# A fifth query buffer in a matrix's padding, and a PSUM copy on another engine

## The edit

A fifth buffer for a pair of heads' queries is laid into the columns NP to ND (64 wide) of the count matrix, in two DMAs whose rows are 64 columns long; the five buffers are used in turn over chunks and pairs, so that the padding holds one pair in five of the seven chunks. The next chunk's first pair is loaded within a chunk, ahead of its third round of slots; the other three stay behind the next chunk's first three slots. The copy of a chunk's sums moves from VectorE to ScalarE, ahead of the seventh exponential of the next chunk. GpSimd clears the padding in the last chunk.

```diff
+        NQS = HEADS // 2 + 1
+        PADS = ND - NP
+        pads = m.at[0:KM, 0:2 * CW // PADS, NP:ND].rearrange("k (z r) n -> k z r n", z=2)
...
+        SUMS_AT = 6
...
-                sp.dma_start(q[0:rows, heads, :], qs[0:rows, heads, ds(c * CW, CW)]).then_inc(q_loaded[h], 16)
+                t = c * HP + h
+                slot = t % NQS
+                if t >= NQS:
+                    hold(sp, scored, PB * ((t - NQS) // HP + 1) - (HP - 1) + (t - NQS) % HP, m.passed)
+                src = qs[0:rows, heads, ds(c * CW, CW)]
+                if slot < HP:
+                    sp.dma_start(q[0:rows, 2 * slot:2 * slot + 2, :], src).then_inc(q_loaded[slot], 16)
+                else:
+                    for z in range(2):
+                        sp.dma_start(pads[:, z], src[:, z].rearrange("k (r n) -> k r n", n=PADS)).then_inc(q_loaded[slot], 16)
...
                 if c:
                     store_rows_of(c - 1)
                     load_rows(c)
+                if c + 1 < NC:
+                    load_queries(c + 1, 0)
                 with sp.Fori(2, NDG) as g:
...
-                for h in range(HP):
-                    hold(sp, scored, PB * (c + 1) - (HP - 1) + h, m.passed)
+                for h in range(1, HP):
                     load_queries(c + 1, h)
...
+                if c == NC - 1:
+                    pool.wait_ge(scored, NC * PB)
+                    pool.memset(m.at[:, :, NP:ND], 0.0)
...
-            def scores(n, i, h):
+            def scores(n, i, h, slot):
...
-                    last = nc.tensor.matmul(m.bank[2 * (n % NS) + z][:, 0:CW], k[i][:, 2 * h + z, :],
-                                            q[:, 2 * h + z, :], start=True, stop=True)
+                    to = m.bank[2 * (n % NS) + z][:, 0:CW]
+                    if slot < HP:
+                        last = nc.tensor.matmul(to, k[i][:, 2 * h + z, :], q[:, 2 * slot + z, :], start=True, stop=True)
+                    else:
+                        last = nc.tensor.matmul(to.rearrange("p (r n) -> p r n", n=PADS), k[i][:, 2 * h + z, :], pads[:, z],
+                                                start=True, stop=True)
...
+            def take_sums(c):
+                act.wait_ge(summed, PB // 2 * (c + 1) + S0)
+                act.wait_ge(out_free, c + 1)
+                nc.scalar.activation(acc[:, :, :], m.ps[:, 2 * NS:2 * NS + 2, 0:CW], ACT.Copy).then_inc(acc_ready, 1)
+
             for n in range(NC * PB):
+                if n % PB == SUMS_AT and n > PB:
+                    take_sums(n // PB - 1)
...
+            take_sums(NC - 1)
...
-            def take_sums(c):
-                v.wait_ge(summed, PB // 2 * (c + 1) + S0)
-                v.wait_ge(out_free, c + 1)
-                v.tensor_copy(acc[:, :, :], m.ps[:, 2 * NS:2 * NS + 2, 0:CW]).then_inc(acc_ready, 1)
...
                 weights(c + 1, 0)
-                take_sums(c)
                 weights(c + 1, 1, range(1))
                 weigh_rows(c)
```

More of the change, by code:

```diff
@@ L1525, in attend @@
         neg = more[:, :, :].rearrange("p z n -> p (z n)").bitcast(BF16)[0:3 * HEADS, 0:ND]
-        q_loaded = [ctx.enter_context(nc.semaphore(f"att_q{i}")) for i in range(HEADS // 2)]
+        q_loaded = [ctx.enter_context(nc.semaphore(f"att_q{i}")) for i in range(NQS)]
         slot_loaded = [ctx.enter_context(nc.semaphore(f"att_slot{i}")) for i in range(DG)]
@@ L1653, in chunk @@
                     for h in range(HP):
+                        t = c * HP + h
                         if i == 0:
-                            pe.wait_ge(q_loaded[h], 16 * (c + 1))
-                        scores((c * SB + i) * HP + h, i % DG, h)
+                            pe.wait_ge(q_loaded[t % NQS], (16 if t % NQS < HP else 32) * (t // NQS + 1))
+                        scores((c * SB + i) * HP + h, i % DG, h, t % NQS)
                         if h % 2 == 0:
@@ L1780, in _ @@
             rest(NC - 1)
-            take_sums(NC - 1)
             weigh_rows(NC - 1)
```

## What the kernel has to compute

```python
Q = jax.nn.relu(x @ query_kernel + query_bias)[row]
K = jax.nn.relu(x @ key_kernel + key_bias)[col]
V = (x @ kernel)[col]
att = jnp.sum(Qh * Kh, axis=-1)                 # per edge and head
alpha = segment_softmax(att, row, num_nodes)
out = jax.ops.segment_sum(Vh * alpha[:, :, None], row, num_segments=num_nodes)
x = _layernorm(x + out.reshape(num_nodes, UNITS) + bias)
```

## The kernel as it stood

| | us |
|---|---|
| median of 3 runs | 2293.35 (2290.33 to 2294.26) |
| the profiled execution's own time | 2294.91 |
| its span in the trace | 2293.2 |
| TensorE busy in the span | 1988.8 (87%) |
| VectorE busy | 1824.2 (80%) |
| ScalarE busy | 1396.5 (61%) |
| GpSimd busy | 539.7 (24%) |

### Profiler output for the unedited kernel

How to read it: one execution, slowest core, us unless ns; L and a number is a source line. 1 busy time by engine, 2 the same in 40 slices (tenths; PEclk the granted TensorE clock), 3 DMA queues, 4 the chain that set the end, 5 groups by cost and what they waited for, 6 DMA issues and landing times. The chain is left out here.

```text
span 2293.2 us, 39801 instructions
## 1 busy us (share of the span) xinstructions
PE 1988.8 (87%) x12771; PEld 921.8 (40%) x12772; DVE 1824.2 (80%) x2668; ACT 1396.5 (61%) x2005; POOL 539.7 (24%) x488
## 2 busy tenths in 40 slices
PE   5888888998498898999989898989898887799998
PEld 3556554666244444444432222222222222354545
DVE  7999994997388888888879999999999998442222
ACT  4998884666265665666659787878787786100000
POOL 3544542111011111111120176029302020310000
PEclk9999999999699999999999999999999999899999
DMA  0000002566500000000024444444444442100000
GB/s 22 0 0 0 0 0 84 183 230 234 130 11 8 11 8 8 11 11 8 11 57 124 113 123 108 122 115 119 115 118 115 117 111 71 38 1 1 1 10 20
DMA packets 278335, 147.14 MB, mean 64 GB/s; under 512 B 175231, under 2 KB 273941, under 8 KB 278190
## 3 DMA queue, kind: packets, MB, share of 16 engines
q1 hardware_dynamic: 275908, 144.06, 22.5%
q10 hardware_dynamic: 2282, 1.20, 0.2%
HBM read 103.40 MB, written 41.78 MB: 63 GB/s over the span
## 5 line engine op out<-in xcount | busy, mean ns | idle before, releaser
L1727 DVE SCALAR_TENSOR_TENSOR counts<-counts,att_a 128x1792 f32<-128x1792 f32 x263 | 530.0, 2063 | 23.8 <-ACT counts L1698 23.8
L1698 ACT ACTIVATE counts<-ps 128x896 f32<-128x896 f32 x526 | 454.4, 915 | 106.0 <-PE ps L1625 104.7
L1625 PE MATMUL ps<-att_q,att_k 99*128 99x448 bf16 x1400 | 335.9, 363 | 28.5 <-issue 24.2
L1634 PE MATMUL ps<-counts,att_v 128*32 128x448 f32 x2104 | 258.0, 563 | 39.7 <-DVE counts L1727 10.9
L499 ACT ACTIVATE counts<-ps 128x899 f32 x261 | 246.8, 946 | 43.4 <-PE ps L446 32.7
L1625 PEld LDWEIGHTS ps<-att_q,att_k 99*128 99x128 bf16 x1400 | 109.9, 99 | 356.1 <-issue 167.0
L619 PE MATMUL ps<-counts 128*128 128x512 bf16 (+1 forms) x1050 | 206.8, 358 | 18.4 <-DVE counts L687 18.4
L442 PE MATMUL ps<-hot 128*128 128x192 bf16 (+1 forms) x523 | 161.8, 327 | 56.4 <-ACT hot L502 47.3
L1444 POOL TENSOR_TENSOR max_far_a<-max_far_a,max_far_b 128x768 bf16<-128x768 bf16 (+1 forms) x50 | 83.6, 1671 | 527.3 <-DVE counts L1474 527.3
L1431 ACT ACTIVATE max_rise<-ps 128x768 f32<-128x768 f32 (+1 forms) x150 | 123.3, 822 | 132.4 <-PE ps L1391 131.6
L1469 DVE CUSTOM_DVE_ANT_1 counts<-ps,counts 128x768 f32<-128x768 f32 (+1 forms) x150 | 146.2, 975 | 72.4 <-ACT counts L1431 47.2
(11 more groups left out here) (240 smaller groups left out, 3419.8 us busy)
## 6 DMA issues: line engine op xcount, KB each, us to landing
att_k<-keys SPq DMA_DIRECT2D x175, 198.0 KB
att_v<-values SPq DMA_DIRECT2D x175, 128.0 KB
counts_turned<-counts SPq DMA_DIRECT2D x25, 784.0 KB, 4.9
att_a<-counts_turned SPq DMA_DIRECT2D x175, 112.0 KB
max_q<-queries SPq DMA_DIRECT2D x25, 192.0 KB, 3.0
att_q<-queries SPq DMA_DIRECT2D x24, 173.2 KB
queries<-fl_cuts SPq DMA_DIRECT2D x24, 128.0 KB
keys<-fl_cuts SPq DMA_DIRECT2D x24, 128.0 KB
```

The costliest lines, as they stand in the source:

```text
L1625: last = nc.tensor.matmul(m.bank[2 * (n % NS) + z][:, 0:CW], k[i][:, 2 * h + z, :], q[:, 2 * h + z, :], start=True, stop=True)
L1634: last = nc.tensor.matmul(m.bank[2 * NS + d % 2][VW * z:VW * (z + 1), 0:CW], vv[d // 2 % DG][:, head, :], quad[(2 * SB * c + d) % NQ][:, z ...
L1698: nc.scalar.activation(e[n % NE][:, :, :], m.ps[:, 2 * (n % NS):2 * (n % NS) + 2, 0:CW], ACT.Exp).then_inc(exped, 1)
L1727: v.scalar_tensor_tensor(w, w, FINITE, a[i % DG][:, :].unsqueeze(1).to_broadcast([P, 4, CW]), op0=ALU.min, op1=ALU.mult).then_inc(weighed, 1)
```

## A guess before measuring

VectorE was taken to bound the attention stage; 1.0 us from the buffer and 0.4 us from the copy at each of six boundaries made some 8 us, the padding perhaps giving back a microsecond: 2285 us expected, between 2277 and 2291.

## On the chip

New time over old: 0.9958, so close to no change.

The changed kernel took 2283.22 us (median of 5 runs, 2279.83 to 2286.26), against 2292.85 us for the kernel before beside it (5 runs, 2290.33 to 2294.26). The ratio is 0.9958, with a 95% interval of 0.9945 to 0.9970: faster by 9.6 us. Timed once more, beside the experiments, it gave 0.9964 (0.9950 to 0.9977). The profiled execution took 2285.24 us, with a span of 2283.4 us.

What follows compares the result with a forecast made beforehand.

Steps and rivals of the forecast that it cites:

- What bounds: Attention stage: VectorE bounds it with 350 weightings of about 2.06 us, idling only 28.8 us before them, at the chunk boundaries.
- The second pair takes the first one's place: Chunk boundary: the second pair's load stands where the first one's stood, so TensorE still waits until about 1398.03.
- The buffer's term: Chunk boundary: after TensorE's wait one pair and one exponential remain instead of two exponentials; VectorE starts about 1.0 us earlier.
- The copy's term: Chunk boundary: moving the 1.08 us copy off VectorE wins only 0.4 us, as transposes, scores and two exponentials follow it.
- The sum: Six chunk boundaries: 1.4 us gained at each, some 8 us in all.
- the microsecond allowed for the padding: Query load into the padding: its small rows may give back a microsecond where it holds the second pair.
- The way to the other side: 250 score matmuls reading 64-column padding pieces: 0.05 us longer each, 12.5 us in all, kernel 2298 us; chance of slower 0.08.
- The reserve: Chunk boundaries: if later waits close too, up to 28.8 us idle and 6.5 us copies to be had; 15 us possible.

## Review

### Why the prediction was right in its total, and where it was wrong in its terms

**The main cause.** The change makes the kernel 8 to 10 us faster because VectorE, which sets the pace in the attention, gets through the six chunk boundaries 8.5 us sooner (90.2 to 81.7 us in the traces; 2.1 us of it were lost again between them in this pair of traces, to adds on GpSimd that the last section tells of). Each part brings about half: with the copy alone on ScalarE the kernel was 4.8 us (2.7 to 6.9) faster and its boundaries 5.5 us shorter, with the fifth buffer alone 4.4 us (1.8 to 6.6) faster and its boundaries 4.4 us shorter.

**What bounds: right.** The prediction had VectorE bound, with its 28.8 us of idle time at the boundaries behind late queries. Of these, 24.7 us do stand at the six boundaries; the other 4.0 us stand ahead of the very first weighting. With the late loads left out 6.0 us were left at the boundaries (10.2 us in all), and issuing the loads ahead of the third slot's took 20.1 us more off the changed kernel.

**The second pair takes the first one's place: right.** The prediction had TensorE go on waiting, for the second pair. Its six waits came to 24.2 us before and to 18.5 + 3.9 = 22.4 us after. The waits of TensorE after the change (us in total, times, longest) show it:

```profile
PE ps L1644 <- DMA att_q<-queries: 18.5, 5, 4.4
...
PE ps L1646 <- DMA counts<-queries: 3.9, 1, 3.9
```

The wait didn't go because the load is still queued behind the next chunk's third slot, which is released late. With five buffers the order of issue alone held it up: the same buffers with that order turned round left no such wait.

**The buffer's term, 1.0 us at a boundary: somewhat too large.** Measured alone it was 4.4 / 6 = 0.7 us (0.3 to 1.1), so the time alone doesn't rule 1.0 out; the trace shows where it fell short. The prediction had reckoned one pair's scores and one exponential less between the end of TensorE's wait and VectorE's start, and that was nearly right: there the six boundaries took 16.6 us before and 11.1 us after, 0.9 us less each. But relative to VectorE's last weighting of the old chunk the awaited load let TensorE start 1.1 us later in all, so the first waits fell by 4.3 us and not by 5.4. Why it came later was not tried.

**The copy's term, 0.4 us at a boundary: half of what it was.** Alone it measured 4.8 / 6 = 0.8 us. Of the copy's 1.08 us the prediction took off what would come back as a longer wait behind the exponentials, and it counted no further than the start of the fourth weighting. Up to there it gave too much: from the start of a chunk's second weighting to that of its fourth the six boundaries took 38.8 us before and 38.1 us with the copy alone on ScalarE. The gain lies behind it: from the fourth's start to the fifth's they took 20.5 us before and 14.8 us with the copy alone. The boundary at 1400 us shows it, first in the kernel before, then in the changed one:

```profile
1410.00 1.27 POOL L1611 TENSOR_TENSOR att_acc<-att_acc,counts 112x512 f32<-112x512 f32 x1 [10.09 <-DVE att_acc L1751]
1410.30 2.85 DVE L1727 SCALAR_TENSOR_TENSOR att_e<-att_e,att_a 128x1792 f32<-128x1792 f32 x1 [0.45 <-ACT att_e L1698]
1414.47 2.03 DVE L1727 SCALAR_TENSOR_TENSOR counts<-counts,att_a 128x1792 f32<-128x1792 f32 x1 [1.32 <-ACT counts L1698]
...
1405.38 1.27 POOL L1628 TENSOR_TENSOR att_acc<-att_acc,counts 112x512 f32<-112x512 f32 x1 [76.99 <-DVE att_acc L1776]
1406.29 2.25 DVE L1757 SCALAR_TENSOR_TENSOR att_e<-att_e,att_a 128x1792 f32<-128x1792 f32 x1 [1.05 <-ACT att_e L1727]
1408.71 2.02 DVE L1757 SCALAR_TENSOR_TENSOR counts<-counts,att_a 128x1792 f32<-128x1792 f32 x1 [0.18 <-ACT counts L1727]
```

The wait ahead of the fourth weighting did grow, from 0.45 to 1.05 us, but it cost nothing, since that weighting itself takes 2.25 us instead of 2.85 us: together 3.30 us in both. The weighting is longer than its usual 2.02 us by about what is left of GpSimd's add of 1.27 us when it starts, 0.97 us before and 0.36 us in the changed kernel, where most of the add runs in the wait. And at two boundaries the wait of 1.32 us behind it shrank to 0.18 us. What the prediction did see is there too, ahead of the third weighting: with both parts in, a wait of 0.26 to 1.16 us appears there at five boundaries, 4.0 us in all, where the copies took 6.5 us.

**The sum: right by two errors.** 6 + 2.4, less the microsecond allowed for the padding, gave "some 8 us"; about 4.4 + 4.8 was measured. A buffer term too large and a copy term too small cancelled; that the total came out so close was luck. The microsecond for the padding doesn't show: at the one boundary where the padding holds the second pair TensorE waited 3.9 us, at the others 3.3 to 4.4 us.

**The way to the other side: did not occur.** The prediction feared 0.05 us more for each score matmul that reads its queries from the padding's pieces. The 250 score matmuls that read the padding take 362 ns on average, the others 362 ns as well. The groups of the changed kernel within the attention:

```profile
L1644 PE MATMUL ps<-att_q,att_k 99*128 99x448 bf16 x1147 | 283.8, 362 | 18.5 <-DMA att_q<-queries 18.5
...
L1646 PE MATMUL ps<-counts,att_k 99*128 99x448 bf16 x250 | 69.9, 362 | 3.9 <-DMA counts<-queries 3.9
```

**The reserve: under-rated.** The prediction named 28.8 us of idle time and 6.5 us of copies as the ceiling and thought 15 us possible. With the loads reordered the kernel came to 28 us below the kernel before (ratio 0.9877, 24 to 32 us). The waits behind the first one hang on it too. After TensorE's stand of 3.90 us the granted clock was 0.51 of full speed between 1394 and 1400 us, which is the 1.2 GHz level; eight of its sum matmuls took 1.72 us there and four score matmuls 1.68 us, against 0.96 and 0.93 us in the reordered kernel, where TensorE hadn't stood and the granted clock from 1380 to 1396 us was 1.00. (There it fell later, to 0.72 in the mean from 1396 to 1402 us, behind a stand of 2.89 us that ended at 1396.81.) How much of the gain is the clock's was not measured apart. That TensorE drops to half its clock after standing idle is also what the Trainium skill states, in "TensorE: Matmul & The Clock Gate" (Part 1: The HAM clock gate); the traces agree.

**What was chance.** The profiled execution of before reached the attention 4.4 us later than that of after, through stages that the change doesn't touch. The other six traces, that of the copy alone with its four buffers too, reached it within 3 us of each other, all earlier than it, and its own 2294.91 us lie above all 35 other timings of that kernel. This is why the difference of the two profiled times isn't read as the change's; the repeated timing and the sum over the boundaries are.

### What to carry to other kernels

An extra buffer moves a wait to the next load in line unless that load can also be issued earlier: look at what stands ahead of it in the in-order queue, and try the order too, which here, with the fifth buffer in place, was worth twice the whole change. When an operation leaves the bounding engine, follow the engine to where its next gaps close, not only to the next instruction: the saved time partly comes back as a wait, and such a wait costs nothing where the instruction behind it would have waited for another engine anyway. Two terms that are wrong in opposite directions give a right total, so run the parts of a two-part change apart.

### What the runs showed of the hardware that was not expected

A GpSimd add of 112x512 fp32 values in SBUF, issued while VectorE ran weightings back to back, either ran for 1.4 to 2.3 us or lasted 68 us, until VectorE paused. In the kernel before:

```profile
1331.50 68.41 POOL L1607 TENSOR_TENSOR counts<-counts 112x512 f32<-112x512 f32 x1 [12.02 <-DMA counts<-state]
...
1439.52 2.27 POOL L1607 TENSOR_TENSOR counts<-counts 112x512 f32<-112x512 f32 x1 [12.36 <-DMA counts<-state]
...
1336.77 5.89 DVE L1727 SCALAR_TENSOR_TENSOR counts<-counts,att_a 128x1792 f32<-128x1792 f32 x3
...
1440.57 6.97 DVE L1727 SCALAR_TENSOR_TENSOR counts<-counts,att_a 128x1792 f32<-128x1792 f32 x3
```

The quick add costs VectorE 1.08 us (three weightings in 6.97 instead of 5.89 us); the one that waits costs it nothing. Between boundaries VectorE took 92.0 us in the chunks with an add of 68 us and 93.1 us in the others after the first chunk. Both kinds occur in one execution: two long ones before, none after, one when the changed kernel was traced again, so a microsecond or two moves with them from one execution to the next.

The Trainium skill, in "SBUF — State Buffer" (SBUF: two separate sides), has VectorE instructions with two SBUF inputs and GpSimd instructions that read SBUF exclude each other, the first one holding the shared port for its whole instruction. The trace agrees that each holds the other up (the 1.08 us above); but the add here was held up over some 35 weightings of 2 us, not over one.
